# Three routing segments instead of two, and the shared expert's third block made behind the experts' visits

### What does this kernel compute?

```python
def reference(x, ctx, ...):                       # x, ctx: (8, 256, 256) fp32
    x = x + attention(layernorm(x), ctx)          # 16 heads of 16
    x = x + moe(layernorm(x))
    return x

def attention(query, c):
    Q, K, V = heads(query @ Wq.T + bq), heads(c @ Wk.T + bk), heads(c @ Wv.T + bv)
    scores = abs(einsum('bhsd,bhtd->bhst', fft(Q), fft(K))) / sqrt(16)
    return merge(softmax(scores) @ V) @ Wo.T + bo

def moe(h):                                       # 2048 tokens, 16 experts, 2 of them for each token
    scores, idx = top_k(h @ router_w.T + router_bias, 2)
    w = softmax(scores)
    out = sum over both choices of w * (silu(h @ gate[e]) * (h @ up[e])) @ down[e]        # 256 -> 128 -> 256
    return out + (silu(h @ sh_gate.T) * (h @ sh_up.T)) @ sh_down.T                        # the shared expert, 256 -> 256 -> 256
```

### What was edited?

The second segment is split in two, so there are three: batches 0 to 4, 5 and 6, and 7. The order of the scatters is written out in `SCATTERS`. The layer norm coefficients of batches 6 and 7 are computed at other places among the scatters. `f_h` and `f_router` of batch 5 move from the chain behind attention into the last batch of attention. Block 2 of the shared expert moves from the chain ahead of the visits to behind them, beside block 3. The weights of the pairs (`gap_exp`, `weights()`) are made before the last units are read, and `END_READS` says after which combined tile each remaining unit is read by VectorE.

```diff
 REGION = TOK + P
 ROUTE_CONSTS = 5
 
-SEGMENT_BATCHES = (5, 8)
-SEGMENTS = [(0, SEGMENT_BATCHES[0] * ST), (SEGMENT_BATCHES[0] * ST, NT - SEGMENT_BATCHES[0] * ST)]
+SEGMENT_BATCHES = (5, 7, 8)
+SEGMENTS = [(first * ST, (end - first) * ST) for first, end in zip((0,) + SEGMENT_BATCHES, SEGMENT_BATCHES)]
 HALVES = [[range(t0, t0 + nt // 2), range(t0 + nt // 2, t0 + nt)] for t0, nt in SEGMENTS]
+
+SCATTERS = [("first", 0, 0), ("first", 0, 1), ("second", 0, 0), ("second", 0, 1), ("first", 1, 0), ("first", 1, 1), ("second", 1, 0),
+            ("first", 2, 0), ("first", 2, 1), ("second", 1, 1), ("second", 2, 0), ("second", 2, 1)]
 
 CHUNKS = 8
 MISC = 2
...
 
 
 
-LAST_BATCH = [("fill", 0), ("o3", 6), ("fill", 1), ("rank", 0), ("fill", 2), ("f_out0", 6), ("fill", 3), ("f_out1", 6), ("o0", 7), ("o1", 7),
-              ("g0", 0), ("g2", 0), ("o2", 7), ("o3", 7)]
-CHAIN = [("g1", 0), ("f_h", 5), ("f_out0", 7), ("f_out1", 7), ("g3", 0), ("f_router", 5), ("f_h", 6), ("f_router", 6), ("f_h", 7), ("d0", 0),
-         ("f_router", 7), ("d1", 0), ("g0", 1), ("rank", 1), ("g1", 1), ("g2", 1), ("g3", 1), ("visits", 0), ("d0", 1), ("g0", 2), ("d1", 1),
-         ("g1", 2), ("g2", 2), ("g3", 2), ("d0", 2), ("d1", 2)]
+LAST_BATCH = [("fill", 0), ("o3", 6), ("fill", 1), ("rank", 0), ("fill", 2), ("f_h", 5), ("f_out0", 6), ("fill", 3), ("f_out1", 6), ("f_router", 5),
+              ("o0", 7), ("o1", 7), ("g0", 0), ("g2", 0), ("o2", 7), ("o3", 7)]
+CHAIN = [("g1", 0), ("f_h", 6), ("f_out0", 7), ("f_out1", 7), ("g3", 0), ("f_router", 6), ("f_h", 7), ("d0", 0), ("rank", 1), ("f_router", 7),
+         ("d1", 0), ("g0", 1), ("rank", 2), ("g1", 1), ("g2", 1), ("g3", 1), ("visits", 0), ("d0", 1), ("d1", 1)]
 
 
 DVE_CHAIN = [("o2", 7), ("o3", 7), ("f_out0", 7), ("f_out1", 7), ("g2", 0)] + CHAIN[4:]
-ACT_CHAIN = [("g0", 0), ("g1", 0), ("f_h", 5), ("h", 6), ("f_h", 6), ("h", 7), ("f_h", 7)] + CHAIN[9:]
-
-LAST_UNITS = [("g0", 3), ("g1", 3), ("g2", 3), ("g3", 3), ("d0", 3), ("d1", 3)]
-
-DOWN_BEHIND = 3
+ACT_CHAIN = [("h", 6), ("g0", 0), ("g1", 0), ("f_h", 6), ("h", 7), ("f_h", 7)] + CHAIN[7:]
+
+LAST_UNITS = [("g0", 2), ("g1", 2), ("g2", 2), ("g3", 2), ("d0", 2), ("d1", 2), ("g0", 3), ("g1", 3), ("g2", 3), ("g3", 3), ("d0", 3), ("d1", 3)]
+
+END_READS = {-1: (("g2", 2), ("g3", 2)), 2: (("d0", 2), ("d1", 2)), 7: (("g2", 3),), 9: (("g3", 3),), 11: (("d0", 3),), 13: (("d1", 3),)}
 
 
 DVE_ORDER = [("sub",), ("reads", "heads"), ("sub",), ("reads", "search"), ("sub", "reads"), ("reads",), ("sub", "reads"), ("o2", "sub", "f_router")]
...
             sp.dma_start(sorted_rows[E * REGION:E * REGION + P, :], clear_tile[:, :]).then_inc(cleared, 16)
             read(sp, "visits", 0)
             tiles = {}
-            for s in range(2):
+            for s in range(len(SEGMENTS)):
                 for half in range(2):
                     sp.wait_ge(first_out[s][half], 16 * len(HALVES[s][half]))
             sp.wait_ge(second_out, 16 * NT)
...
             def first(s, half):
 
                 for t in HALVES[s][half]:
+                    if t == HALVES[0][1][2]:
+                        layernorm_2(B - 2)
                     sort(t, 0, first_out[s][half])
 
-            def second(s, half, between=None):
+            def second(s, half, number):
 
                 tiles = HALVES[s][half]
                 pool.wait_ge(first_out[s][half], 16 * len(tiles))
                 at = slice(tiles[0], tiles[-1] + 1)
                 nc.gpsimd.tensor_copy(h_all[:, at, D:D + 1].bitcast(U32), pair_number[:, 1, at].unsqueeze(2)).then_inc(numbered, 1)
-                pool.wait_ge(numbered, 2 + 2 * s + half)
+                pool.wait_ge(numbered, number)
                 for t in tiles:
-                    if t == tiles[-1] and between is not None:
-                        layernorm_2(between)
+                    if t == HALVES[0][1][1]:
+                        layernorm_2(B - 1)
                     sort(t, 1, second_out)
 
-            pool.wait_ge(pos_done, 1)
             pool.wait_ge(numbered, 1)
-            pool.wait_ge(h_ready, SEGMENT_BATCHES[0])
-            for half in range(2):
-                first(0, half)
-            layernorm_2(B - 2)
-            second(0, 0, B - 1)
-            second(0, 1)
-            pool.wait_ge(h_ready, B)
-            pool.wait_ge(pos_done, 2)
-            for half in range(2):
-                first(1, half)
-            for half in range(2):
-                second(1, half)
+            number = 1
+            for which, s, half in SCATTERS:
+                if which == "first":
+                    if half == 0:
+                        pool.wait_ge(h_ready, SEGMENT_BATCHES[s])
+                        pool.wait_ge(pos_done, s + 1)
+                    first(s, half)
+                else:
+                    number += 1
+                    second(s, half, number)
 
         def pool_experts(pool):
 
...
                     normalise_heads(B - 1)
                 if (name, at) == ("f_router", B - 2):
                     largest(SEGMENTS[1][0], NT - ST)
+                    choose(1)
                 if (name, at) == ("f_router", B - 1):
                     largest(NT - ST, NT)
-                    choose(1)
-                if (name, at) == ("rank", 1):
-                    place(1)
+                    choose(2)
+                if name == "rank":
+                    place(at)
+                if (name, at) == ("rank", 2):
                     visits()
                 if name == "visits":
                     words()
...
                     result(v - 2)
             for v in (VISITS - 2, VISITS - 1):
                 result(v)
-            for name, at in LAST_UNITS[:4]:
+            weights()
+            for name, at in END_READS[-1]:
                 misc_read_of(name, at)
-            weights()
             for t in range(NT):
                 dve.wait_ge(y_in_done[t // (NT // CHUNKS)], 16)
                 nc.vector.scalar_tensor_tensor(y_in[:, 0, t, :], y_in[:, 0, t, :], weight[:, 0, t:t + 1], x1[:, t, :],
                                                ALU.mult, ALU.add).then_inc(part_done, 1)
                 if t > 0:
                     combine(t - 1)
-                if t == DOWN_BEHIND:
-                    for name, at in LAST_UNITS[4:]:
-                        misc_read_of(name, at)
+                for name, at in END_READS.get(t, ()):
+                    misc_read_of(name, at)
+                    read(dve, name, at)
             combine(NT - 1)
 
         def act_experts(act, normalise_2, evacuate):
...
                 if v >= 1:
                     hidden_t(v - 1)
             hidden_t(VISITS - 1)
+            act.wait_ge(gap_done, 1)
+            nc.scalar.activation(gap_exp[:, :], gap[:, :], ACT.Exp).then_inc(gap_exp_done, 1)
             for name, at in LAST_UNITS:
                 if name not in DVE_USES:
                     evacuate(name, at)
-            act.wait_ge(gap_done, 1)
-            nc.scalar.activation(gap_exp[:, :], gap[:, :], ACT.Exp).then_inc(gap_exp_done, 1)
 
         def pe_experts(pe, shared_use):
 
...
             less_max(B - 1, FIRST_ORDER[4])
             misc_read_of("f_out1", B - 2)
             less_max(B - 1, FIRST_ORDER[5])
+            misc_read_of("f_router", B - 3)
             misc_read_of("o0", B - 1)
             less_max(B - 1, FIRST_ORDER[6])
             misc_read_of("o1", B - 1)
...
                     normalise_2(B - 3)
                 if n > 0:
                     take_exp(B - 1, FIRST_ORDER[n - 1])
+                if n == 4:
+                    evacuate("f_h", B - 3)
             take_exp(B - 1, FIRST_ORDER[PAIR_SLOTS - 1])
             act_experts(act, normalise_2, evacuate)
 
```

More of the change, by code:

```diff
@@ L275, in program @@
         small = lambda names, dt=F32: [sb(name, [P, E + 1], dt) for name in names]
-        counts = small(("counts0", "counts1"))
+        counts = small(("counts0", "counts1", "counts2"))
         ones_f, visits_of, visits_end, visits_from, visit_base, begun, past = small(
@@ L379, in program @@
         visits_made = sem("visits_made")
-        first_out = [[sem(f"first_out{s}{half}") for half in range(2)] for s in range(2)]
+        first_out = [[sem(f"first_out{s}{half}") for half in range(2)] for s in range(len(SEGMENTS))]
         second_out = sem("second_out")
@@ L415, in strict_order @@
                 nc.vector.tensor_scalar(before[:, :], row_iota[:, :], row_number[:, 0:1], None, ALU.is_gt).then_inc(before_done, 1)
-                nc.vector.memset(counts[0][:, E:E + 1], 0.0)
-                link(nc.vector.memset(counts[1][:, E:E + 1], float(P * WORDS)))
+                link(nc.vector.memset(counts[-1][:, E:E + 1], float(P * WORDS)))
             def largest(t0, t1):
@@ L449, in place @@
                 else:
-                    nc.vector.tensor_tensor(counts[1][:, 0:E], counts[0][:, 0:E], found[:, nt, :], ALU.add)
```

(5 more changed lines are left out.)

### Where does the old version spend its time?

The page is one execution under the profiler, slowest core; times in us unless marked ns, Lnnn a source line. Parts: engine busy times, 40 slices in busy tenths (PEclk is TensorE's granted clock), DMA queues, the critical chain, the costliest instruction groups (busy, mean ns, idle before and its releaser), DMA issues.

```text
span 361.9 us, 6981 instructions
## 1 busy us (share of the span) xinstructions
PE 315.1 (87%) x2241; PEld 211.0 (58%) x2241; DVE 250.2 (69%) x553; ACT 214.3 (59%) x378; POOL 194.0 (54%) x201
## 2 busy tenths in 40 slices
PE   3789989998999999998888599898899999999840
PEld 2445555655656655655455345654688888887430
DVE  1498889999997988988899776462243434344197
ACT  2426888898797888886776864211255555554300
POOL 3543757366566483566354787757055656566300
PEclk9899999999999999999898699999999999999995
DMA  6803653641745327209332122257444545441296
GB/s 192 268 1 134 199 165 132 196 155 34 232 147 168 106 111 234 117 32 321 117 119 76 74 92 77 95 202 246 118 145 147 166 141 158 141 143 58 69 382 246
DMA packets 37314, 53.87 MB, mean 149 GB/s; under 512 B 7450, under 2 KB 30109, under 8 KB 35232
## 3 DMA queue, kind: packets, MB, share of 16 engines
q1 hardware_dynamic: 33488, 44.77, 37.7%
q0 software_dynamic: 3792, 8.66, 6.9%
HBM read 40.16 MB, written 15.21 MB: 153 GB/s over the span
## 4 chain that ended last, share of the span: by engine, by line
PE 55%; DVE 19%; ACT 11%; issue 7%; POOL 4%; DMA 2%; SPq 1%; DVEq 0%; POOLq 0%; ACTq 0%
PE ps L1225 15%; PE ps L705 11%; PE ps L1343 6%; PE ps L726 6%; PE ps L1258 5%; DVE neg_max L958 4%; ACT z L1116 4%; PE ps L1370 4%; POOL sorted_rows L543 3%; PE ps L694 3%; ACT z L1125 2%; DVE o_norm L976 2%; DVE z L947 2%; DVE w_gu L641 2%; DVE x L610 2%
## 5 line engine op out<-in xcount | busy, mean ns | idle before, releaser
L958 DVE TENSOR_REDUCE neg_max<-ps 128x4 f32<-128x1024 f32 x64 | 77.2, 1212 | 12.7 <-PE ps L1358 4.0
L889 POOL TENSOR_TENSOR z<-z,all_max 128x1024 f32<-128x1024 f32 x22 | 54.8, 2490 | 55.1 <-ACT z L1116 55.0
L1116 ACT ACTIVATE z<-ps 128x1024 f32<-128x1024 f32 x60 | 61.3, 1021 | 22.1 <-PE ps L1343 20.7
L1343 PE MATMUL ps<-q_t,k_head 32*128 32x256 f32 x448 | 64.4, 405 | 6.5 <-ACT z L1116 4.4
L1125 ACT ACTIVATE z<-z 128x1024 f32<-128x1024 f32 x60 | 63.2, 1054 | 7.7 <-DVE z L947 5.0
L583 POOL DMA_INDIRECT y_dram<-xn,ids x47 | 46.2, 984 | 39.9 <-issue 28.9
L1370 PE MATMUL ps<-k_head,q_t 32*128 32x512 f32 x224 | 64.1, 648 | 0.0
L1343 PEld LDWEIGHTS ps<-q_t,k_head 32*128 32x128 f32 x448 | 38.9, 186 | 27.7 <-ACT z L1116 15.2
L705 PE MATMUL ps<-w_gu,xn_t 128*128 x188 | 48.5, 380 | 0.0
L947 DVE TENSOR_TENSOR z<-z,all_max 128x1024 f32<-128x1024 f32 x38 | 47.1, 1241 | 1.3 <-DMA all_max<-max_dram 0.7
L593 DVE TENSOR_TENSOR k_t<-ps,k_t 128x128 f32<-128x128 f32 x47 | 13.7, 291 | 45.6 <-ACT k_t L660 45.6
(11 more groups left out here) (141 smaller groups left out, 512.3 us busy)
## 6 DMA issues: line engine op xcount, KB each, us to landing
all_max<-max_dram SPq DMA_DIRECT2D x16, 1024.0 KB, 4.8
ctx_t<-sorted_rows SPq DMA_DIRECT2D x47, 136.0 KB, 2.3
w_gu<-y_dram SPq DMA_DIRECT2D x8, 512.0 KB, 6.6
sorted_rows<-clear_tile SPq DMA_DIRECT2D x17, 136.0 KB, 2.2
x<-in_x SPq DMA_DIRECT2D x8, 256.0 KB, 5.9
ctx_t<-in_ctx_t SPq DMA_DIRECT2D x8, 256.0 KB, 5.2
w_gu<-in_gate SPq DMA_DIRECT2D x4, 512.0 KB, 6.4
w_gu<-in_up SPq DMA_DIRECT2D x4, 512.0 KB, 7.7
```

The costliest lines, as they stand in the source:

```text
L889: nc.gpsimd.tensor_tensor(z_tile(b, u, kt), z_tile(b, u, kt), all_max[:, u // 2, u % 2, :], ALU.add).then_inc(less_max_done[1], 1)
L958: nc.vector.tensor_reduce(neg_max[:, g, 8 * hp:8 * hp + 8].rearrange("p (j t) -> p j t", t=ST)[:, :, t], src.rearrange("p r (m k) -> p (r ...
L1116: nc.scalar.activation(z_tile(b, u, kt), ps_slot[SLOT_AT["t", b, i] % SCORE_SLOTS].rearrange("p r n -> p (r n)"), ACT.Abs).then_inc(abs_do ...
L1343: last = nc.tensor.matmul(dst[:, r, m * S:m * S + S], k_head[at, b % QK, m, g, kt * P:kt * P + P], q_t[at, b % QK, g, :], start=True, stop ...
```

### How fast was the old version?

| | |
|---|---|
| time, median of 3 runs | 366.66 us (365.31 to 366.85) |
| profiled execution, its own time | 363.71 us |
| its span in the profile | 361.9 us |
| TensorE matmul busy | 315.1 us (87%) |
| VectorE busy | 250.2 us (69%) |
| ScalarE busy | 214.3 us (59%) |
| GpSimd busy | 194.0 us (54%) |
| chain of waits that ended last | PE 55%, DVE 19%, ACT 11%, issue 7%, POOL 4%, DMA 2% |
| mean granted TensorE clock | 0.964 |

### What happened to the run time?

Run time went up by 2.0%.

| | before | changed |
|---|---|---|
| time, median (each its own runs, same chip) | 365.99 us (364.44 to 366.85, 4 runs) | 371.76 us (370.06 to 375.42, 4 runs) |
| ratio to before, 95% interval | | 1.0195 (1.0147 to 1.0244), about 7 us |
| profiled execution, its own time | 363.71 us | 375.42 us |
| its span | 361.9 us | 373.6 us |
| TensorE / VectorE / ScalarE / GpSimd busy | 315.1 / 250.2 / 214.3 / 194.0 us | 319.9 / 255.5 / 215.4 / 193.6 us |

The account below looks back on a forecast made before the run. GpSimd's scatters were taken to bound the kernel ahead of the visits, VectorE's combining behind them. 366.7 - 2.0 (scatters) + 4.0 (tail) + 0.8 (clock) = 369.5 us; predicted 369.4, range 365.8 to 372.2.

Parts of the forecast that it names:

- the 2.0 us credited for the scatters' wait: Ahead of the visits: GpSimd's 2.86 us wait for positions goes; after added copies and later clearing stores, 2.0 us gained.
- The clock at the start of the visits: TensorE idles some 6 us before the first visit, so first visits may run at half clock: +0.8 us.
- The tail: Behind the visits: block 2 raises TensorE's work to 21.4 us; combining ends at 26 instead of 22 us; +4.0 us taken.
- The way to the other side: VectorE's reads slip into transfer waits, TensorE keeps full clock, whole 2.86 us kept: about 365 us; faster by over 0.5%: 0.15.

### Why was the prediction wrong?

The forecast was 369.4 us, slower by 2.7 us. Measured were 371.76 us, a ratio of 1.0195 (1.0147 to 1.0244) to before, about 7 us slower. The direction was right, the size far too small: two terms of the sum were too small and one, a gain, did not come.

**The main cause.** The shared expert's block 2 was moved from a place where it filled a wait to a place where it adds to the end. With that move alone, and two routing segments as before, the kernel took a ratio of 1.0222 (1.0181 to 1.0263) to before, as much as with the whole change. Its trace shows the stretch from the first read of sorted rows to the last down product at 82.84 us and the tail behind that at 30.18, where the kernel before had 81.10 and 25.42 and the changed kernel 83.15 and 30.14. With the three segments alone, and block 2 left where it was, the ratio was 1.0156 (1.0119 to 1.0193), though only 3.0 us lie behind the first scatter in its trace. The two parts do not add up to the whole in the timed runs; the differences ahead of the first scatter are not explained.

**The step that failed: the 2.0 us credited for the scatters' wait.** The prediction said that the positions of batches 5 and 6 come before batch 7 is routed, so that GpSimd's wait of 2.86 us for them goes, and after some costs credited 2.0 us. They did not: the wait was 3.64 us, and the first read came 0.92 us later after the first scatter, not 2 us sooner. Two placements in the diff do this. In TensorE's order the rank product of batches 5 and 6 stands behind batch 7's transposes; and the layer norm coefficients that these need were put two scatters later on GpSimd, so that GpSimd computed them from 232.38 us on, although VectorE's statistics for them were there at 229.1. TensorE stood still for 4.86 us, came back at half clock (`d0` 3.62 instead of 1.89 us), and ranks, counts and clearing stores all came late. With the coefficients back at their old place alone, the wait vanished, the first read came 49.88 us after the first scatter (52.40 before the change), and the kernel's ratio was 1.0123 (1.0067 to 1.0179; it overlaps that of the changed kernel, but the stretches agree with a gain of 3.0 us). With only the rank product moved ahead, the wait vanished too, but the clearing stores, which need batch 7, then ended the stretch at 52.17 us, and the ratio showed no gain (1.0189, 1.0097 to 1.0281). The prediction knew that the clearing stores would be later, but followed no engine's order from the new batch 7 to them.

**The clock at the start of the visits: right mechanism, 0.8 us allowed, 2.05 us measured.** The prediction expected some 6 us without work on TensorE and then first visits at half clock. TensorE had no work for 8.18 us, from 254.5 us until the rows came; the granted clock fell from 1.00 to 0.50, the lower level, and was back at 1.00 at about 267.5 us, some 5 us into the visits. With 16 more matmul calls, whose sums nobody reads, put into the pause the clock stayed at 1.00, and from the first gate product to the last down product it took 77.4 us, against 77.5 before the change and 79.1 in the changed kernel; the other 0.4 us lie in the first transposes of the visits. As a remedy this is not shown: that filling took 13.9 us, ended too late and made the kernel slower (ratio 1.0383), and with half of it the clock fell again and these products took 79.1 us. The Trainium skill, "TensorE: Matmul & The Clock Gate", section "What's actually happening", says that the default state is throttled and that activity releases the throttle; this trace agrees, as the clock fell in the pause and rose in the visits. The 0.8 us was not worked out from any row.

**The tail: 4.0 us forecast, 4.72 measured, partly for another reason.** The prediction let TensorE's 21.4 us of products set it, with their end 23.5 us after the visits. They ended after 23.6 us, but with 5.3 us of these products left out the tail fell only to 29.22 us. By the trace, VectorE, which combines the experts' results, is as much the limit: its combining went from 13.95 to 19.44 us. Four more reads of the shared expert's products lie in it, 2.8 us; waits for products come to 2.1 us, and 0.5 us are small gaps between more instructions. Against this stand 0.7 us by which it begins sooner, as forecast, because the weights are ready. The prediction had these 2.7 us of VectorE's work in its text, but did not count them in the time of the tail.

**The way to the other side**, that VectorE's reads slip into time in which the combining waits for its transfers, did not come: before and after the change no wait for these transfers lies within the combining.

Sum of the steps (scatters, visits, tail): +0.92 + 2.05 + 4.72 = +7.69 us in the traces, where -2.0 + 0.8 + 4.0 = +2.8 had been forecast. The missed gain accounts for 2.9 us of that gap, the clock for 1.25 and the tail for 0.7.

### What carries over to other kernels?

An event is only as early as the in-order queue of every engine on the way to it lets it be: when a stage is split so that its first part can go ahead, walk each engine's order and see that nothing of the later part stands in front. Work that fills a wait costs nothing where it is; moving it out has the price of its new place and of the idle engine it leaves, here half clock for the matmuls that follow. And when two engines share a tail, count the other engine's reads too: with 5.3 us of the added matmuls left out, the tail became only 0.9 us shorter.

### What did the runs show of the hardware?

- The granted clock also fell behind waits much shorter than the 8.18 us ahead of the visits. With the rank product moved ahead, TensorE waited 2.18 and 0.78 us around the transposes of batch 7; the clock was 0.94 from 230 to 235 us and 0.50 from 235 to 240. With the coefficients back at their old place it waited 2.15 us at the same point, had dense matmuls behind it, and stayed at 1.00. With the short filling ahead of the visits, TensorE did 7.03 us of matmuls and waited 1.30 us, and the mean clock was 0.72 from 262 to 266 us; this is one trace, of the longest execution of that kernel. A pause that is filled almost to its end can still be followed by a slow start.
- The first scatter, up to which all these programs do almost the same, started between 202.2 and 208.4 us in the profiled executions of nine kernels. Of the 4.0 us between the kernel before and the changed one, 2.4 us were there when the last layer norm coefficients of the start were computed (23.22 and 25.63 us). No run explains this spread. It goes into the timed ratios, and it is why the stretches were compared from the first scatter.
